# A two-layer gated attention and feed-forward kernel: eight low parts and two scalings move between engines, and the work between the layers is ordered anew

## The chip, the cores and the metric

The kernel runs on the 8 cores of one Trainium2 chip. Each core takes 2 of the 16 sequences, 512 tokens in all, and no core waits for another. The metric is the device time of the slowest core in microseconds (us). Before the change it is 371.73 us, the median of 3 runs (371.62 to 372.55).

## The reference

Two layers, each a cross attention and a feed-forward part, all added to the running `x` through tanh gates. The change touches the end of layer 0's feed-forward part (weights and activations rounded in blocks of 32 to FP8) and everything up to the start of layer 1's feed-forward part (weights of 4 bits).

```python
def _L0_ffn_ref(x, gate_w, up_w, down_w):          # _mx_dequant: blocks of 32, scale = max/448, rounded to fp8
    gate = _mx_dequant(x2d) @ _mx_dequant(gate_w).T
    up   = _mx_dequant(x2d) @ _mx_dequant(up_w).T
    h = jax.nn.silu(gate) * up
    out = _mx_dequant(h) @ _mx_dequant(down_w).T
...
def _L1_xattn_ref(Z, kv, decay, W_in, b_in, W_out, b_out, gamma, beta):
    summary = jnp.mean(proj, axis=1, keepdims=True)  # one row for each sequence
    y = Z + summary
    return (y - mu) / jnp.sqrt(var + LN_EPS) * gamma + beta
def _L1_ffn_ref(x, gate_up_packed, gate_up_scales, down_packed, down_scales):
    w_gu = _dequant_fp4(gate_up_packed, gate_up_scales, GROUP_SIZE)   # one scale for 128 inputs
    h = jax.nn.silu(gate) * up
    y = jnp.einsum('bsi,hi->bsh', h, w_down)
    return y / rms
...
x = x + jnp.tanh(g_ffn[0]) * _L0_ffn_ref(_layernorm(x, axis=-1), ...)
x = x + jnp.tanh(g_xattn[1]) * _L1_xattn_ref(_layernorm(x, axis=-1), ctx_2048, ...)
x = x + jnp.tanh(g_ffn[1]) * _L1_ffn_ref(_layernorm(x, axis=-1), ...)
```

## The kernel before, in words

Every engine has its program written out by hand; the order of the Python statements in an engine's block is the order of its instructions, and semaphores are the only tie between engines. The 512 tokens are four tiles of 128 tokens. Products run in a format of which one operand holds only part of a float32, so each operand is kept as a high part and a low part (the value less its high part), and `split_matmul` makes three products of 512 columns of them (high by high, high by low, low by high; line 65 of the profile).

**An item.** Layer 0's feed-forward works on items of 128x512: 48 tiles of weights (`w`, numbers 0 to 47), 4 of `x`, and 16 hidden tiles (`h`, here h0 to h15, one for each pair of a block of 512 inner features and a token tile). Each item passes through a chain over all engines: DVE takes maxima, scales and inverses and scales the values (`maxima`, `scales_of`, `inverses`, `scaled_values`), ACT takes `absolute`, DVE `round_`, ACT `rounder`, POOL the two steps of `back` (lines 894 and 896), PE turns the tile into bank 7 (`turn_item`), ACT writes the high part (`high`), and the low part is either a subtraction on DVE (`low` of DVE, line 581: bank less high part) or, for the items in `low_by_pe`, one product more on PE that takes the high part off the bank (`remainder`) and a copy on ACT (`low` of ACT, line 1094). A bank of turned values is free only once the low part is written: the next turn waits for it.

**The tail of layer 0.** Up to slot `T0` - 1 (64) a loop over slots sets the order. Then come the lines that are written out: unit u (`gate(u)`, `up(u)`, `down(u)`, 12 products each) for the last four hidden tiles, h12 to h15 (`LATE`, numbered q = 0 to 3 in `quantise(q)`, `hidden_of[q]`, `mix_order[q]`). In DVE's program `hidden(u)` is silu times up, and `quantise(q)` is `hidden` and the chain up to the scaled values. Into the same stretch falls the third sub-layer for each token tile q: `add_y`, three times `statistics` (mean and variance) with `rstd_of(q, k)` on POOL, `add_summary`, `times_gamma`, `add_mixed` on DVE, `shift_x` on POOL, `normed3` on ACT, then the turn `turn3(q)`, `x3_high(q)` on ACT and `x3_low(q)` on DVE (line 673).

**Layer 1's feed-forward.** 14 steps (`steps`): the inner features come in 11 blocks of 128; blocks 0, 1 and 2 are done first for the first two token tiles (steps 0 to 2, 256 columns), then for the other two (steps 3 to 5), and the other eight for all four (512 columns). A step is 8 pairs of products (`products(i, which)`), whose banks ACT (`first_scaled`, `up_first`, `up_part`) and DVE (`gate_group`, `up_group`) empty with the scales; then silu, the product, its high and low part, and `down3(i)`, issued two steps later. Steps 0 to 2 need `x3_low` of q = 0 and 1, step 3 needs all four. DVE's tables `early`, `amid` and `beside` put the rest of tiles 2 and 3 between the groups of steps 0 to 2. PE takes its instructions strictly in the order written.

## Time and profile before

| | |
|---|---|
| median of 3 runs | 371.73 us (371.62 to 372.55) |
| the profiled execution's own time | 373.61 us |
| its span on the slowest core, core 7 | 371.8 us |
| spans of the eight cores | 365.2 to 371.8 us |
| busy: PE, DVE, ACT, POOL | 86%, 85%, 62%, 60% |

In the trace, the steps of the chain have lines: 554 to 575 and 581 DVE, 1072, 1077, 1090, 1094 ACT, 894 and 896 POOL, 1313 the turns, 1331 a remainder, 65 the products of three, 1427 the products of layer 1. The trace calls the 4-bit tiles fp_..., the turned `x` of both layers xT_..., and the input of `turn3` x_quantised, since the tiles share their space. "[1.50 <-DVE hT_lo L581]" behind a row says that the engine sat idle for 1.50 us before it, until that instruction released it. The page's row of the granted TensorE clock and its row of PE's busy tenths, both in 40 slices of the span (9.3 us each), read:

```profile
PE   1779868899599999999999998987377799999983
PEclk9988995679899999999999999999876899999998
```

Slices 26 to 32 (from 242 us) hold the stretch between the layers.

### The profile page before, as it was taken

The page shows a single profiled execution, that of the slowest core. Times are in us where ns is not written, and L with a number is a line of the kernel's source. Part 1 is how long each engine was busy: PE and PEld are TensorE (multiplying, and loading weights), DVE is VectorE, ACT ScalarE, POOL GpSimd, SP SyncE. Part 2 cuts the span into 40 slices and gives each one's busy share as a digit, 9 for nine tenths or more (in the row PEclk, how much of TensorE's full clock was granted, in tenths as well). Part 3 has the DMA queues.
Part 4 walks back from the last instruction along what each step waited for, and adds up shares of the span by engine and source line. Part 5 has one row for each costly group of instructions (what it writes and reads, how often), then busy time and mean ns, then how long its engine had stood idle before and what let it go on. Part 6 is the DMA issues. An engine that isn't in the chain of part 4 may idle for free. (4 is left out here: it accounts for less than half of the span.)

```text
span 371.8 us, 5049 instructions; the slowest of 8 cores (365.2 to 371.8 us)
## 1 busy us (share of the span) xinstructions
PE 319.1 (86%) x1430; PEld 244.6 (66%) x1430; DVE 317.9 (85%) x647; ACT 229.5 (62%) x409; POOL 224.6 (60%) x244
## 2 busy tenths in 40 slices
PE   1779868899599999999999998987377799999983
PEld 0667646765477777777777776765265677687862
DVE  2879997779989999999999987889859699999873
ACT  2697865565567777787767874324223468677732
POOL 3766936646678887888877984454635311434343
PEclk9988995679899999999999999999876899999998
DMA  5992221100123722132221100110000102321003
GB/s 161 285 313 100 70 62 28 31 29 28 43 72 86 244 58 76 65 87 61 70 69 58 30 0 0 38 36 2 0 2 0 35 1 57 51 62 47 0 0 115
DMA packets 15188, 23.89 MB, mean 64 GB/s; under 512 B 2101, under 2 KB 5941, under 8 KB 15160
## 3 DMA queue, kind: packets, MB, share of 16 engines
q1 hardware_dynamic: 15160, 23.57, 21.7%
q8 instruction: 12, 0.20, 0.2%
q14 instruction: 16, 0.13, 0.1%
HBM read 22.51 MB, written 1.05 MB: 63 GB/s over the span
## 5 line engine op out<-in xcount | busy, mean ns | idle before, releaser
L894 POOL TENSOR_TENSOR w_tiles<-w_tiles,rounders 128x512 f32<-128x512 f32 x48 | 55.9, 1164 | 34.1 <-ACT rounders L1077 33.8
L65 PE MATMUL bank<-mx_weights_hi,xT_hi 128*128 128x512 f32 x128 | 55.5, 434 | 0.0
L896 POOL TENSOR_TENSOR w_tiles<-w_tiles,mx_scales 128x512 f32<-128x512 f32 x48 | 50.4, 1049 | 3.8
L65 PE MATMUL bank<-mx_weights_lo,xT_hi 128*128 128x512 f32 x128 | 52.0, 406 | 0.0
L65 PE MATMUL bank<-mx_weights_hi,xT_lo 128*128 128x512 f32 x128 | 51.8, 405 | 0.0
L1077 ACT ACTIVATE rounders<-w_tiles 128x512 bf16<-128x512 f32 x48 | 30.2, 630 | 24.4 <-DVE w_tiles L575 24.4
L1072 ACT ACTIVATE rounders<-bank 128x512 bf16<-128x512 f32 x68 | 40.2, 591 | 7.3 <-DVE bank L569 7.2
L65 PE MATMUL bank<-mx_weights_hi,hT_hi 128*128 128x512 f32 x96 | 40.3, 420 | 4.3 <-DVE hT_lo L581 2.8
L920 POOL TENSOR_TENSOR up_sums<-up_sums,up_parts 128x512 f32<-128x512 f32 (+1 forms) x14 | 15.0, 1069 | 40.8 <-DVE fp_words L611 30.8
L1313 PE MATMUL bank<-identity,w_tiles 128*128 128x128 f32 x192 | 31.1, 287 | 9.2 <-DVE hT_lo L581 4.3
L65 PE MATMUL bank<-mx_weights_hi,hT_lo 128*128 128x512 f32 x96 | 38.4, 400 | 0.0
L65 PE MATMUL bank<-mx_weights_lo,hT_hi 128*128 128x512 f32 x96 | 38.1, 397 | 0.0
L1313 PEld LDWEIGHTS bank<-identity,w_tiles 128*128 128x128 f32 x192 | 23.6, 146 | 20.8 <-issue 11.2
L554 DVE TENSOR_REDUCE bank<-w_tiles 128x16 f32<-128x512 f32 x48 | 32.9, 686 | 3.9 <-DMA w_tiles<-in_w_tiles 3.9
L1090 ACT ACTIVATE mx_weights_hi<-bank 128x512 fp32r<-128x512 f32 x48 | 28.4, 591 | 11.9 <-PE bank L1313 10.6
L575 DVE SCALAR_TENSOR_TENSOR w_tiles<-rounders,bank 128x512 f32<-128x512 bf16 x48 | 32.5, 678 | 2.8 <-ACT rounders L1072 2.8
L569 DVE TENSOR_TENSOR bank<-w_tiles,bank 128x512 f32<-128x512 f32 x48 | 32.9, 685 | 0.0
L688 DVE SCALAR_TENSOR_TENSOR w_tiles<-bank,group_scales,w_tiles 128x512 f32<-128x512 f32 (+1 forms) x42 | 26.4, 629 | 4.9 <-ACT w_tiles L1131 2.9
L65 PEld LDWEIGHTS bank<-mx_weights_hi,xT_lo 128*128 128x128 f32 x128 | 24.9, 194 | 6.1
L65 PEld LDWEIGHTS bank<-mx_weights_hi,xT_hi 128*128 128x128 f32 x128 | 25.2, 197 | 4.8 <-issue 0.9
L65 PEld LDWEIGHTS bank<-mx_weights_lo,xT_hi 128*128 128x128 f32 x128 | 25.0, 196 | 4.2
L1427 PE MATMUL bank<-xT_hi,mx_weights_hi 128*128 128x512 f32 x64 | 26.0, 406 | 0.5 <-DVE w_tiles L688 0.4
(154 smaller groups left out, 813.9 us busy)
## 6 DMA issues: line engine op xcount, KB each, us to landing
w_tiles<-in_w_tiles SPq DMA_DIRECT2D x48, 256.0 KB, 2.6
fp_words<-in_fp_packed SPq DMA_DIRECT2D x11, 192.0 KB, 2.4
fp_scales_bc<-in_fp_down_scales SPq DMA_DIRECT2D x11, 128.0 KB, 3.1
x_residual<-in_x SPq DMA_DIRECT2D x2, 512.0 KB, 6.1
ctx_tiles<-in_ctx SPq DMA_DIRECT2D x2, 512.0 KB, 9.3
ctx_transposed<-in_ctxT SPq DMA_DIRECT2D x2, 512.0 KB, 12.1
W_inT_sb<-in_W_inT SPq DMA_DIRECT2D x1, 1024.0 KB
W_outT_sb<-in_W_outT SPq DMA_DIRECT2D x1, 1024.0 KB
```

Of the source, the lines that this page charges most:

```text
L65: mm = pe.matmul(out, stationary[a], moving[b], start=first and n == 0, stop=last and n == 2)
L554: dve.tensor_reduce(maxima_of(n), blocks_of(n), AX.X, ALU.max, apply_absolute_value=True).then_inc(maxima_ready, 1)
L569: dve.tensor_tensor(values_bank(n)[:].rearrange("p (k i) -> p k i", i=BLOCK), blocks_of(n), inverse_of(n).unsqueeze(2).to_broadcast([P, NS ...
L575: dve.scalar_tensor_tensor(out=source(n), in0=A[:, n % NA], scalar=ROUNDER_MIN, in1=values_bank(n)[:], op0=ALU.max, op1=ALU.add).then_inc( ...
L688: dve.scalar_tensor_tensor(out=h, in0=group_bank(i, g)[:, 0:width(i)], scalar=group_s[:, steps[i][0], g:g + 1], in1=h, op0=ALU.mult, op1=A ...
L894: pool.tensor_tensor(v, v, A[:, n % NA], ALU.subtract).then_inc(unrounded, 1)
L896: pool.tensor_tensor(blocks, blocks, scale[:, n % NSC].unsqueeze(2).to_broadcast([P, NS, BLOCK]), ALU.mult).then_inc(dequantised, 1)
L1072: act.activation(A[:, n % NA], values_bank(n)[:], ACT.Abs, scale=ROUNDER_GAIN).then_inc(abs_ready, 1)
L1077: act.activation(A[:, n % NA], source(n), ACT.Copy).then_inc(rounder_ready, 1)
L1090: act.activation(parts(n)[0], pT[:].rearrange("p (k i) -> p k i", i=P), ACT.Copy).then_inc(hi_ready, 1)
L1313: mm = pe.matmul(target[:, k * P:(k + 1) * P], src[:, k * P:(k + 1) * P], ident[:], is_transpose=True, start=k == 0 or not more, stop=k == ...
L1427: mm = pe.matmul(group_bank(i, g)[:, 0:width(i)], w, X3T[part][:, k, columns(i)], start=part == 0, stop=part == 1)
```

## The change

Four more items have their low part made by PE and ACT: w46, w47, h12 and h14 (`turned_in[T0 - 1][1]`, `last_w`, `index[("h", LATE[0])]`, `index[("h", LATE[2])]`); so have all four `x3_low`, by the new `remainder3` and ACT's `x3_low`. The two scalings of `gamma` and `beta` by the gate go from DVE to ACT. DVE thus gives up ten instructions, PE gets eight products of 512 columns, ACT ten activations. The order of PE, DVE, ACT and POOL from slot 64 to step 3 is written anew: turns and remainders stand between blocks of products instead of between whole units, the codes of the first three 4-bit blocks are made before h13's chain (blocks 0 and 1) and right behind its rounding (block 2), and tile 2 and 3's vector work moves forward.

```diff
+    low_by_pe |= {turned_in[T0 - 1][1], last_w, index[("h", LATE[0])], index[("h", LATE[2])]}
...
-            def x3_low(q):
-                dve.wait_ge(x3hi_ready, q + 1)
-                dve.tensor_tensor(X3T[1][:, :, at], turned3_bank(q)[:].rearrange("p (k i) -> p k i", i=P), X3T[0][:, :, at].bitcast(F32),
-                                  ALU.subtract).then_inc(x3lo_ready, 1)
...
-            for s in range(T0):
+            for s in range(T0 - 1):
                 slot(s)
...
                 maxima(n)
-                low(hidden_of[q - 1])
+                if q == 0:
+                    low(turned_in[T0 - 1][0])
...
             add_y(final_sum[0])
             statistics(0, 0)
+            low(hidden_of[1])
             add_summary(0)
             statistics(0, 1)
+            times_gamma(0)
             quantise(2)
...
-            early = {1: [lambda: add_mixed(2), lambda: add_summary(3), lambda: norm_stats(2, 2), lambda: norm_stats(3, 1),
-                         lambda: norm_mean_var(2, 2), lambda: norm_mean_var(3, 1)]}
-            amid = {0: [lambda: add_y(final_sum[3]), lambda: statistics(3, 0), lambda: times_gamma(2)],
-                    1: [lambda: times_gamma(3)]}
+            amid = {0: [lambda: add_mixed(2), lambda: statistics(2, 2), lambda: add_summary(3)],
+                    1: [lambda: add_mixed(3)]}
             beside = {
-                1: [lambda: add_mixed(3), lambda: statistics(3, 2), lambda: fp4_value(HB - 1)],
-                2: [lambda: x3_low(2), lambda: x3_low(3)]}
+                0: [lambda: statistics(3, 1), lambda: times_gamma(3)],
+                1: [lambda: statistics(3, 2), lambda: fp4_value(HB - 1)]}
...
+            def gated(affine):
+                act.activation(affine, affine, ACT.Copy, scale=gates[:, 1:2]).then_inc(affine_ready, 1)
+            def x3_low(q):
+                act.wait_ge(remainder3_ready, q + 1)
+                act.activation(X3T[1][:, :, t * P:(t + 1) * P], turned3_bank(q)[:].rearrange("p (k i) -> p k i", i=P),
+                               ACT.Copy).then_inc(x3lo_ready, 1)
...
+            beside = {1: [lambda: x3_high(2), lambda: x3_low(2)],
+                      2: [lambda: x3_high(3), lambda: fp4_value_high(HB - 1), lambda: x3_low(3)]}
...
+            def remainder3(q):
+                pe.wait_ge(x3hi_ready, q + 1)
+                pe.matmul(turned3_bank(q)[:], minus_ident[:], X3T[0][:, :, t * P:(t + 1) * P], start=False, stop=True,
+                          skip_group_check=True).then_inc(remainder3_ready, 1)
...
-            turn3(0)
-            down(LATE[2])
+            up(LATE[3], (0, 1, 2))
+            turn_item(hidden_of[2])
+            up(LATE[3], (3,))
+            remainder(hidden_of[2])
+            down(LATE[2])
+            turn3(0)
+            remainder3(0)
             turn_item(hidden_of[3])
-            down(LATE[3], (0, 1))
+            down(LATE[3])
             turn3(1)
-            down(LATE[3], (2, 3))
+            remainder3(1)
             for i in range(NSTEP + 2):
                 if i < NSTEP:
-                    products(i, (0, 1, 2, 3))
+                    products(i, (0, 1, 2, 3, 4, 5, 6, 7))
...
+                if i == HB - 2:
+                    turn3(2)
+                    remainder3(2)
```

PE, at the end of layer 0, before: the last product of `up(15)`, the turn of h14, `turn3(0)`, then `down(14)`. Bank 7's items are h_quantised, a turned tile of layer 1 is x_quantised.

```order
L65 MATMUL bank<-mx_weights_hi,xT_lo 128x512
L1313 MATMUL bank<-identity,h_quantised 128x128 x4
L1313 MATMUL bank<-identity,x_quantised 128x128 x4
L65 MATMUL bank<-mx_weights_hi,hT_hi 128x512
L65 MATMUL bank<-mx_weights_lo,hT_hi 128x512
L65 MATMUL bank<-mx_weights_hi,hT_lo 128x512
```

PE, the same place now: the last products of `down(14)`, `turn3(0)`, `remainder3(0)` (line 1412), the turn of h15, then `down(15)`.

```order
L65 MATMUL bank<-mx_weights_lo,hT_hi 128x512
L65 MATMUL bank<-mx_weights_hi,hT_lo 128x512
L1327 MATMUL bank<-identity,x_quantised 128x128 x4
L1412 MATMUL bank<-xT_hi,minus_identity 128x512
L1327 MATMUL bank<-identity,h_quantised 128x128 x4
L65 MATMUL bank<-mx_weights_hi,hT_hi 128x512
```

`turn3(0)` has gone behind `down(14)`, and a product that waits for `x3_high(0)` stands between it and the turn of h15.

ACT, before, from `normed3(0)` to `normed3(1)`.

```order
L1115 ACTIVATE x_quantised<-x_residual,minus_mean_rstd,rstd 128x512
L1121 ACTIVATE xT_hi<-bank 128x4x128
L1072 ACTIVATE rounders<-bank 128x512
L1077 ACTIVATE rounders<-h_quantised 128x512
L1101 ACTIVATE fp_hi<-fp_words 128x1024
L1090 ACTIVATE hT_hi<-bank 128x512
L1115 ACTIVATE x_quantised<-x_residual,minus_mean_rstd,rstd 128x512
```

ACT, the same place now.

```order
L1117 ACTIVATE x_quantised<-x_residual,minus_mean_rstd,rstd 128x512
L1064 ACTIVATE rounders<-bank 128x512
L1069 ACTIVATE rounders<-h_quantised 128x512
L1123 ACTIVATE xT_hi<-bank 128x4x128
L1111 ACTIVATE xT_lo<-bank 128x4x128
L1082 ACTIVATE hT_hi<-bank 128x512
L1117 ACTIVATE x_quantised<-x_residual,minus_mean_rstd,rstd 128x512
```

`x3_high(0)` has gone behind the two activations of h15's chain, the low part is new, and the 4-bit codes of block 2 have gone forward, out of this piece.

DVE, before, in steps 0 and 1 of layer 1: the groups 2 and 3 of step 0, the table `early`, then group 1 of step 1 and `times_gamma(3)`.

```order
L688 SCALAR_TENSOR_TENSOR w_tiles<-bank,group_scales,w_tiles 128x256
L666 SCALAR_TENSOR_TENSOR x_residual<-x_quantised,rstd,x_residual 128x512
L651 SCALAR_TENSOR_TENSOR x_quantised<-x_residual,rstd,summary_bc 128x512
L637 BN_STATS ln_stats<-x_residual 128x6
L637 BN_STATS ln_stats<-x_quantised 128x6
L643 BN_AGGR mean_var<-ln_stats 128x2 x2
L688 SCALAR_TENSOR_TENSOR w_tiles<-bank,group_scales,w_tiles 128x256
L699 SCALAR_TENSOR_TENSOR up_sums<-bank,group_scales,up_sums 128x256
L658 SCALAR_TENSOR_TENSOR x_quantised<-x_quantised,mean_var,gamma_bc 128x512
```

DVE now, from group 1 of step 0 (both its rows first).

```order
L678 SCALAR_TENSOR_TENSOR w_tiles<-bank,group_scales,w_tiles 128x256
L689 SCALAR_TENSOR_TENSOR up_sums<-bank,group_scales,up_sums 128x256
L670 SCALAR_TENSOR_TENSOR x_residual<-x_quantised,rstd,x_residual 128x512
L639 BN_STATS ln_stats<-x_residual 128x6
L645 BN_AGGR mean_var<-ln_stats 128x2
L653 SCALAR_TENSOR_TENSOR x_quantised<-x_residual,rstd,summary_bc 128x512
L678 SCALAR_TENSOR_TENSOR w_tiles<-bank,group_scales,w_tiles 128x256
```

`add_mixed(2)` and `add_summary(3)` (lines 666 and 651, now 670 and 653) have gone forward from behind step 0's last group to behind its first; `add_y` of tile 3, which stood there, has gone ahead of step 0.

## Rows read from the trace of the kernel before

**Rows 1.** The spans and granted clocks of the cores: the slowest and the fastest.

```profile
core 6: 365.2 us, clock 0.951
core 7: 371.8 us, clock 0.933
```

**Rows 2.** Core 7 by stretches: us, length, busy time and (x) instructions, clock, DMA, GB/s.

```profile
260.00:297.00 37.00, 24.11 (x102) 19.18 (x101) 28.54 (x54) 12.73 (x25) 18.18 (x31) 0.77 0.03 9
297.00:372.00 75.00, 66.08 (x294) 51.38 (x293) 63.62 (x119) 46.43 (x80) 25.59 (x27) 0.98 0.16 41
```

**Rows 3.** PE in order of time: start us, us, engine, line, operation [idle before].

```profile
221.94 0.40 PE L1331 MATMUL bank<-mx_weights_hi,minus_identity 128*128 128x512 f32 x1
...
225.25 0.63 PE L1313 MATMUL bank<-identity,w_tiles 128*128 128x128 f32 x4 [1.50 <-DVE hT_lo L581]
...
237.15 0.50 PE L65 MATMUL bank<-mx_weights_hi,hT_hi 128*128 128x512 f32 x1
237.48 0.39 PE L65 MATMUL bank<-mx_weights_lo,hT_hi 128*128 128x512 f32 x1
237.71 0.40 PE L65 MATMUL bank<-mx_weights_hi,hT_lo 128*128 128x512 f32 x1
...
249.96 0.50 PE L65 MATMUL bank<-mx_weights_hi,hT_hi 128*128 128x512 f32 x1 [0.95 <-DVE hT_lo L581]
...
255.62 0.60 PE L1313 MATMUL bank<-identity,h_quantised 128*128 128x128 f32 x4
258.02 0.66 PE L1313 MATMUL bank<-identity,x_quantised 128*128 128x128 f32 x4 [1.80 <-ACT x_quantised L1115]
```

**Rows 4.** PE from h15's turn to step 3.

```profile
266.56 0.66 PE L1313 MATMUL bank<-identity,h_quantised 128*128 128x128 f32 x4 [4.49 <-POOL h_quantised L896]
268.74 0.80 PE L65 MATMUL bank<-mx_weights_hi,hT_hi 128*128 128x512 f32 x1 [1.52 <-DVE hT_lo L581]
269.34 0.63 PE L65 MATMUL bank<-mx_weights_lo,hT_hi 128*128 128x512 f32 x1
269.76 0.63 PE L65 MATMUL bank<-mx_weights_hi,hT_lo 128*128 128x512 f32 x1
...
274.45 0.28 PE L1427 MATMUL bank<-xT_hi,fp_hi 128*128 128x256 f32 x1
...
279.31 0.35 PE L1427 MATMUL bank<-xT_hi,fp_hi 128*128 128x256 f32 x1 [2.42 <-DVE w_tiles L688]
...
295.09 0.50 PE L65 MATMUL bank<-fp_hi,hT_hi 128*128 128x512 f32 x1 [0.95 <-DVE hT_lo L712]
...
296.59 0.28 PE L1427 MATMUL bank<-xT_hi,fp_hi 128*128 128x256 f32 x1
```

**Rows 5.** DVE: gamma's scaling, h15's chain, its low part, `x3_low(1)`, two `add_mixed`.

```profile
230.27 0.48 DVE L678 TENSOR_SCALAR gamma_bc<-gamma_bc,tanh_gates 128x512 f32<-128x512 f32 x1
...
252.28 0.74 DVE L666 SCALAR_TENSOR_TENSOR x_residual<-x_quantised,rstd,x_residual 128x512 f32<-128x512 f32 x1
...
256.99 0.68 DVE L542 TENSOR_TENSOR h_quantised<-h_quantised,bank 128x512 f32<-128x512 f32 x1
...
261.26 0.68 DVE L575 SCALAR_TENSOR_TENSOR h_quantised<-rounders,bank 128x512 f32<-128x512 bf16 x1
...
265.64 1.42 DVE L666 SCALAR_TENSOR_TENSOR x_residual<-x_quantised,rstd,x_residual 128x512 f32<-128x512 f32 x1
...
268.03 0.66 DVE L581 TENSOR_TENSOR hT_lo<-bank,hT_hi 128x512 fp32r<-128x512 f32 x1
...
273.19 0.69 DVE L673 TENSOR_TENSOR xT_lo<-bank,xT_hi 128x512 fp32r<-128x512 f32 x1 [0.69 <-ACT xT_hi L1121]
```

**Rows 6.** ACT: a low part from PE's remainder, `normed3(2)`.

```profile
222.38 0.60 ACT L1094 ACTIVATE mx_weights_lo<-bank 128x512 fp32r<-128x512 f32 x1 [0.26 <-PE bank L1331]
...
284.68 0.81 ACT L1115 ACTIVATE x_quantised<-x_residual,minus_mean_rstd,rstd 128x512 f32<-128x512 f32 x1 [3.55 <-POOL minus_mean_rstd L934]
```

**Rows 7.** POOL: the two steps of `back(h15)`.

```profile
263.91 1.15 POOL L894 TENSOR_TENSOR h_quantised<-h_quantised,rounders 128x512 f32<-128x512 f32 x1
265.14 1.37 POOL L896 TENSOR_TENSOR h_quantised<-h_quantised,mx_scales 128x512 f32<-128x512 f32 x1
```

123 lines of the change are left out of this document (69 added, 54 removed).

## The prediction

> **What bounds the kernel now.** I read the page first, then the cores, then the stretches, then each engine in order of time. The page's busy shares say little: PE and DVE are both near 85%. The stretches say more [rows 2]. From 297 us to the end PE is busy for 66.08 of 75 us at clock 0.98, and the chain that ended last is there almost all PE. From 260 to 297 PE is busy for 24.11 of 37 us and the clock is 0.77: this is the stretch between the layers, and here no engine is full (DVE 28.54 of 37). So the end of the kernel is set by the moment at which layer 1's step 3 starts on PE, 296.59 us on core 7 [rows 4], plus a rest of some 75 us that the change leaves alone. The question is how much earlier step 3 starts.
>
> The order of time on PE shows where the stretch loses [rows 3, 4]: 1.50 us before w46's turn, 0.95 before `down(13)`, 1.80 before `turn3(0)`, 4.49 before h15's turn (it waits for POOL's `back`), 1.52 before `down(15)`, 2.42 inside step 1. These are waits for a chain that runs over all engines: DVE, ACT, DVE, ACT, POOL, PE, ACT, DVE. Core 7 is the slowest by 6.6 us against core 6 [rows 1]; the other cores show the same holes in this stretch, and core 7 is late already when it comes there. So what is won there is won by the slowest core too.
>
> **The prices.** A product of 512 columns costs 0.23 us from start to start (237.48 to 237.71), and 0.42 us at the lower clock (269.34 to 269.76) [rows 3, 4]. A remainder has the length of such a product (0.40 against 0.39) [rows 3], so I take 0.23 or 0.42 for it. A low part costs DVE 0.66 to 0.69 [rows 5] and ACT 0.60 [rows 6]. DVE gives up eight of these and two scalings of 0.48: 8 x 0.68 + 2 x 0.48 = 6.4 us. PE gets 8 x 0.23 = 1.8 us, ACT some 10 x 0.6 = 6 us, where it is busy for 12.73 of 37 us [rows 2]. None of these sums is the gain: the gain is what the chain makes of it. I walk it in four pieces, with these durations and the old gaps between them.
>
> **Piece 1, up to `down(12)` (237.15 us).** The 1.50 us before w46's turn are filled with two blocks of `down(10)` (six products, 1.4 us). Against this stand three remainders (0.7 us), and the one of w47 waits: on ACT its high part is queued behind `silu(13)`, which waits for the end of `gate(13)`, while PE needs it one block later; silu, high part and hand-over are some 1.3 us, one block of `up(13)` covers 0.7, so PE stands for about 0.6. Net +0.2 us, bounds -0.7 and +1.5. The scalings of gamma and beta on ACT lie beside products and are needed only by `times_gamma(0)`: nothing. I put piece 1 at 0.2.
>
> **Piece 2, up to h15's turn (266.56).** h13 is turned before `up(14)`, not behind it, so its low part is ready when `down(13)` comes: the 0.95 us go. `turn3(0)` no longer stands before `down(14)`: its 1.80 us go, and a wait of about 0.8 comes for h14's low part (turn, high part, one remainder, low part, with only one block of `up(15)`, 0.7 us, in between). `up(15)` ends 1.2 us earlier, at about 254.6. DVE before started `hidden(15)` at 256.99, though `up(15)` was issued before h14's turn at 255.62 and ended with it, at about 255.8 [rows 3, 5]: it had `codes(2)` and the statistics of tiles 0 and 1 in front. Now the codes lie further ahead, in DVE's waiting time for `up(13)` and behind h13's rounding, and a low part less is in the chain; `hidden(15)` starts at about 255.1. From there to `round_` it was 4.3 us (261.26); now `statistics(1, 1)` and `times_gamma(1)` stand in it instead of two low parts and an `add_summary`, which is even: about 259.3. Rounding 0.68, `rounder` 0.63, and POOL is free: before, `back(h15)` started at 263.91 because `shift_x(1)` and `rstd_of(1, 1)` were ahead of it and late [rows 7]; now both are done by 259.5. 260.7 + 2.5 = 263.2 us for h15's turn, 3.4 us earlier. The bounds: only the 0.95 and the 1.2 (2.0), or all of it and no wait for h14's low part (4.2).
>
> One thing here is new and not free: `remainder3(0)` stands between `turn3(0)` and h15's turn, and waits for `x3_high(0)`, which stands on ACT behind `rounder(h15)`. That ends at 260.7, so the remainder comes at 261.4, while h15's tile is ready at 263.2: 1.8 us of cover, and then it costs nothing. Were POOL faster or ACT later by that much, it would cost what is beyond.
>
> **Piece 3, up to the first product of layer 1 (274.45).** From h15's turn to `down(15)` it was 2.18 us (266.56 to 268.74) [rows 4]; DVE's `low(h15)` stands behind `statistics(2, 0)`, which is done by then: 265.3. Then 12 products. Before, they ran at the lower clock, after a hole of 6 us with one turn in it, and the hole is still there (two short pieces of PE work from 258.6 to 265.3). At the lower clock they end at 265.3 + 12 x 0.42 = 270.4, at the full one at 268.1. Behind them there is now nothing to cover the end: `turn3(1)` (0.7 at the lower clock), high part 0.6, remainder 0.4, low part 0.6, with hand-overs 2.9 us, where before `down(15)`'s second half hid the turn and `x3_low(1)` (273.19). The first product then comes at 273.3, 1.1 us earlier than before; at the full clock at 270.5, 3.9 earlier. I take the lower clock, since what PE did before it is alike: 1.1 us. So of the 3.4 us of piece 2 this piece gives back 2.3.
>
> **Piece 4, the steps 0 to 2 (22.14 us from 274.45 to 296.59).** The hole of 2.42 us in step 1 stays: between group 1 and group 2 of step 0 DVE has `add_mixed(2)`, `statistics(2, 2)`, `add_summary(3)` where it had `add_y`, `statistics(3, 0)`, `times_gamma(2)`, three 128x512 operations either way. What goes is behind it. Before, `normed3(2)` held ACT until 284.68, after a wait of 3.55 us for POOL [rows 6], since `add_mixed(2)` came behind step 0; ACT's `up_part(1)` and silu stood behind it. Now `add_mixed(2)` is done some 4 us earlier in the step and `normed3(2)` waits for nothing. DVE further has two low parts less (1.2 us), and `add_summary(3)`, `times_gamma(3)` lie earlier. Walking the groups: step 1's last group ends 9.8 us after the first product, `product(0)` 10.1, h's high part 10.5, `x3_high(2)` 11.1; then `remainder3(2)` lets PE start step 2 at 11.3, though its banks were free at about 9.3: a new hole of 2 us. Step 2's groups on DVE start at 12.8 (before 15.9), `down3(0)` at 14.1, `turn3(3)` 15.5, `remainder3(3)` 16.8, `down3(1)` 17.0, step 3 at 18.4. That is 3.7 us less, at the full clock. PE's work on this path (half of step 2, two `down3`, a turn and two remainders) is about 6 us at the lower clock and 3 at the full one; before, the clock was low in parts of it too (`down3(0)`), but full in `down3(1)` at 295.09. I take off 0.6 for that: 3.1 us. Bounds 0.7 (lower clock all through) and 3.7.
>
> **The sum.** 1.1 + 3.1 = 4.2 us (the pieces 1 and 2 are contained in the 1.1). The profiled execution would go from 373.61 to 369.4, of which the span of 371.8 to 367.6; the runs' median is 1.88 us below the profiled execution, and 371.73 - 4.2 = **367.5 us**. Less than 0.3%, 1.1 us, counts as no change.
>
> A place where a rule speaks against the change: `add_mixed` took 0.74 us at 252.28 but 1.42 at 265.64, where POOL's second step of `back(h15)` ran from 265.14 [rows 5, 7]. By the Trainium skill, SBUF — State Buffer, Who interferes with whom, a VectorE instruction with two SBUF inputs and a GpSimd one that reads SBUF exclude each other for a whole instruction, and one with at most one SBUF input is not touched. By that rule, the low parts that leave DVE (a bank and a high part) are the ones that never suffered, and those that stay, `add_mixed`, `times_gamma`, `product`, do, which is why it is a rival below.
>
> **The rivals.**
> *A, the clock stays up* in `down(15)` and in steps 0 to 2. PE's holes before 259 us are smaller (0.25, 0.6, 0.8 instead of 1.50, 0.95, 1.80). Gain 3.9 + 3.7 = 7.6: 364.1 us. Against it: the hole from 258.6 to 265.3 is as before.
> *B, little arrives.* The lower clock through all of steps 0 to 2 (0.7 instead of 3.1) leaves 1.1 + 0.7 = 1.8 us: 369.9. Or DVE's all-SBUF operations meet POOL's: in step 0 and 1 `add_mixed(2)`, `add_mixed(3)`, `times_gamma(3)`, `product(0)` lie beside `shift_x(3)` and `add_parts`, each with a possible 0.68 us (1.42 - 0.74): 4 x 0.68 = 2.7 off 4.2 leaves 1.5: 370.2. Both together would be a loss of 0.9, 372.6; what of B gains less than 1.1 us I count as no change, at about 371.5. For B: before, only some of such operations were long. Against: before had them too.
> *C, slower: PE stands at the remainders.* PE takes them in order, and each of the four `remainder3` waits for a high part that ACT has behind other work; in step 1 for `product(0)`, `h3_high(0)` and `x3_high(2)`, in step 2 for `normed3(3)`, silu and `h3_high(1)`, which need POOL's `rstd_of(3, 2)` in front of `add_parts(1)`. I have 2.0 us for the first and 1.3 for the second. If POOL's or ACT's order makes each of them 3 us longer, 6 us are lost against 4.2: 373.5 us. It decides from a standing of 4 us per remainder. For it: `normed3(2)` stood for 3.55 us in just such a queue before [rows 6]. Against: its source comes earlier now.
> *D, the change moves the waits and nothing else*: h15's chain is set by the same five hand-overs, 371.7.
>
> **Chances.** The forecast's own case (a gain of 3 to 6 us) 0.42; A 0.14; B with more than 1.1 us gained 0.18; B's rest and D, no change, 0.12; C 0.14. Faster 0.74, same 0.12, slower 0.14. The range: with A at its lower end and the no-change cases at its upper one, 364.0 to 372.0 us leaves out most of C and the far end of A.
>
> **What would show it.** Piece 1: `down(12)` starts within 0.5 us of where it was against w46's turn, and PE waits for ACT's high part of w47. Piece 2: no wait before `down(13)`; h15's turn waits for POOL, and starts some 38 us after w46's (before 41.3). Piece 3: after `down(15)` PE waits twice, for `x3_high(1)` and `x3_low(1)`, and the granted clock tells whether it is 1.1 or 3.9. Piece 4: `normed3(2)` with no wait for POOL, a wait of 2 us at `remainder3(2)`, and 18.4 to 21 us from the first product to step 3. It is wrong if `remainder3(0)` is what h15's turn waits for, or if the steps 0 to 2 take over 22 us.

## The result and the profile after

The changed kernel takes 372.64 us, the median of 20 runs (370.75 to 379.1), the kernel before 371.4 us beside it (20 runs). The ratio of the runs is 1.0033, with an interval of 1.0018 to 1.0048: the change makes the kernel 0.33% **slower**, about 1.2 us. The prediction of 367.5 us, with a range of 364.0 to 372.0, is wrong in its direction and by 5 us. Some executions of every kernel here fall into a slower state of the chip, at 378 us and more; they count in the medians and ranges, and not in the ratios. The profiled execution has a span of 369.8 us on its slowest core, core 3, and its cores lie between 366.8 and 369.8, where before they lay between 365.2 and 371.8 [rows 1].

From the page of the changed kernel, DVE's busy tenths in 40 slices of the span and the tenths of the granted TensorE clock in them:

```profile
DVE  2879997789989999999999987887658399999873
PEclk9989998589899999999999999999666799999998
```

Slices 28 to 31 (counted from 0; 259 to 296 us) are the stretch between the layers. Before, the clock read 8, 7, 6, 8 there and now it reads 6, 6, 6, 7; DVE, busy for 8 or 9 tenths nearly everywhere else, has 6, 5, 8 and 3. The stretches of core 3 say the same in microseconds:

```profile
260.00:297.00 37.00, 26.84 (x108) 21.63 (x108) 21.32 (x47) 13.84 (x28) 16.10 (x28) 0.68 0.03 9
297.00:370.00 73.00, 64.01 (x282) 49.75 (x280) 62.24 (x116) 45.67 (x78) 25.59 (x27) 0.98 0.14 42
```

Against [rows 2] DVE's busy time between the layers went from 28.54 to 21.32 us: VectorE did give up its work. PE's is 26.84 us instead of 24.11, at a clock of 0.68 instead of 0.77. Over all eight cores DVE's was 28.0 to 29.2 us and is now 21.2 to 23.5, PE's was 24.1 to 28.1 and is now 26.0 to 27.8, and the clock was 0.77 to 0.82 and is now 0.68 to 0.82: three cores of the changed kernel have a clock as before, and five a lower one. The stretch behind is as before.

PE of core 3 in order of time, the rows that answer to [rows 3] and [rows 4]:

```profile
222.68 0.63 PE L1327 MATMUL bank<-identity,w_tiles 128*128 128x128 f32 x4
...
228.65 0.50 PE L1345 MATMUL bank<-mx_weights_hi,minus_identity 128*128 128x512 f32 x1 [0.48 <-ACT mx_weights_hi L1082]
...
234.49 0.39 PE L65 MATMUL bank<-mx_weights_hi,hT_hi 128*128 128x512 f32 x1
...
252.18 0.66 PE L1327 MATMUL bank<-identity,h_quantised 128*128 128x128 f32 x4 [0.57 <-POOL h_quantised L888]
...
253.15 0.40 PE L65 MATMUL bank<-mx_weights_hi,xT_lo 128*128 128x512 f32 x1
...
259.93 0.51 PE L1412 MATMUL bank<-xT_hi,minus_identity 128*128 128x512 f32 x1 [1.74 <-ACT xT_hi L1123]
262.24 1.11 PE L1327 MATMUL bank<-identity,h_quantised 128*128 128x128 f32 x4 [1.81 <-POOL h_quantised L888]
264.77 0.79 PE L65 MATMUL bank<-mx_weights_hi,hT_hi 128*128 128x512 f32 x1 [1.41 <-DVE hT_lo L583]
265.36 0.63 PE L65 MATMUL bank<-mx_weights_lo,hT_hi 128*128 128x512 f32 x1
265.79 0.63 PE L65 MATMUL bank<-mx_weights_hi,hT_lo 128*128 128x512 f32 x1
...
270.05 1.05 PE L1327 MATMUL bank<-identity,x_quantised 128*128 128x128 f32 x4
271.80 0.51 PE L1412 MATMUL bank<-xT_hi,minus_identity 128*128 128x512 f32 x1 [0.69 <-ACT xT_hi L1123]
272.99 0.38 PE L1447 MATMUL bank<-xT_hi,fp_hi 128*128 128x256 f32 x1 [0.69 <-ACT xT_lo L1111]
...
285.29 0.80 PE L1412 MATMUL bank<-xT_hi,minus_identity 128*128 128x512 f32 x1 [3.12 <-ACT xT_hi L1123]
```

The first row is w46's turn, 252.18 is h14's, 253.15 the last product of `up(15)`, 262.24 h15's turn. All landmarks below are counted from w46's turn, so that kernels and cores can be compared (where a core's record of that turn is missing, it is aligned by h14's). The waits that the change was to remove are gone or smaller: nothing before `down(13)`, 1.81 us instead of 4.49 before h15's turn. In their place PE stands 1.74 us at `remainder3(0)`, 1.41 before `down(15)`, and 3.12 at `remainder3(2)` (285.29; 2.4 to 3.15 over the cores). `down(15)` and `down3(0)` of step 2 run in between at the lower clock: 0.43 us apart (265.36 to 265.79, and 289.30 to 289.73), where products of this width are 0.23 apart at the full one [rows 3].

The landmarks of each kernel on PE, in us behind w46's turn, lowest and highest of the eight cores; the clock is that of 258 to 296 us:

| kernel | h15's turn | `down(15)` | first product of layer 1 | step 3 | PE's end | clock |
|---|---|---|---|---|---|---|
| before | 41.0 to 41.3 | 43.5 to 44.0 | 48.7 to 49.9 | 69.9 to 71.3 | 138.8 to 140.2 | 0.76 to 0.82 |
| predicted (core 7) | 38.0 | 40.1 | 48.1 | 67.1 | | |
| after | 39.55 | 41.9 to 42.1 | 48.8 to 50.3 | 69.4 to 72.0 | 138.05 to 140.75 | 0.69 to 0.82 |

The gain of some 1.5 us at h15's turn (1.4 to 1.8) is there on every core; at the first product it is gone. Core 1 of the changed kernel shows that the clock is what took it:

```profile
264.50 0.80 PE L65 MATMUL bank<-mx_weights_hi,hT_hi 128*128 128x512 f32 x1 [1.41 <-DVE hT_lo L583]
265.09 0.63 PE L65 MATMUL bank<-mx_weights_lo,hT_hi 128*128 128x512 f32 x1
265.52 0.63 PE L65 MATMUL bank<-mx_weights_hi,hT_lo 128*128 128x512 f32 x1
...
267.81 0.40 PE L65 MATMUL bank<-mx_weights_hi,hT_lo 128*128 128x512 f32 x1
268.05 0.40 PE L65 MATMUL bank<-mx_weights_hi,hT_hi 128*128 128x512 f32 x1
...
271.20 0.38 PE L1447 MATMUL bank<-xT_hi,fp_hi 128*128 128x256 f32 x1 [0.69 <-ACT xT_lo L1111]
```

Same program, same wait of 1.41 us, but here the clock rises in the middle of `down(15)`: the products go from 0.43 to 0.24 us apart, and the first product comes 6.70 us after `down(15)`, where core 3 needs 8.22.

### The profile page after: what moved, and what is told of

It reads as the page before. It is cut to its first block and busy times, and to the rows that moved or that the text cites. A ratio compares the mean times of both kernels' runs of the same rounds, so it can differ in the third digit from the quotient of the medians.

```text
span 369.8 us, 5065 instructions; the slowest of 8 cores (366.8 to 369.8 us)
## 1 busy us (share of the span) xinstructions
PE 319.6 (86%) x1438; PEld 244.9 (66%) x1438; DVE 310.2 (84%) x637; ACT 235.6 (64%) x419; POOL 226.4 (61%) x244
## 5 line engine op out<-in xcount | busy, mean ns | idle before, releaser
L1069 ACT ACTIVATE rounders<-w_tiles 128x512 bf16<-128x512 f32 x48 | 30.3, 630 | 24.1 <-DVE w_tiles L577 24.1
L912 POOL TENSOR_TENSOR up_sums<-up_sums,up_parts 128x512 f32<-128x512 f32 (+1 forms) x14 | 15.2, 1089 | 39.8 <-DVE fp_words L613 30.6
```

The source lines that it names most:

```text
L1069: act.activation(A[:, n % NA], source(n), ACT.Copy).then_inc(rounder_ready, 1)
```

## The experiments

My theory after the result was that the new order is good and the clock takes it back: PE stands in the new places, and what follows each stand runs at the lower clock. The first rival was that the tail or the steps alone lose, by their waits.

### Each half of the change alone

`e1_new_tail_old_steps` has the new order up to the first product of layer 1, and in steps 0 to 2 the order of before, `x3_low(2)` and `x3_low(3)` on DVE. Its core, in DVE's and in PE's program, against the changed kernel (each entry of the tables is a lambda, which is left out here):

```diff
-            times_gamma(2)
-            add_y(final_sum[3])
-            statistics(3, 0)
-            amid = {0: [add_mixed(2), statistics(2, 2), add_summary(3)], 1: [add_mixed(3)]}
+            early = {1: [add_mixed(2), add_summary(3), norm_stats(2, 2), norm_stats(3, 1), ...]}
+            amid = {0: [add_y(final_sum[3]), statistics(3, 0), times_gamma(2)], 1: [times_gamma(3)]}
...
-                    products(i, (0, 1, 2, 3, 4, 5, 6, 7))
-                if i == HB - 2:
-                    turn3(2)
-                    remainder3(2)
+                    products(i, (0, 1, 2, 3))
+                if i == HB - 1:
+                    turn3(2)
+                    down3(i - 2, 0)
```

ACT and POOL have the old order there too. `e2_old_tail_new_steps` is the other way round: before's tail with the steps of the changed kernel.

> The changed kernel up to the first product of layer 1, and the old order of steps 0 to 2 (x3_low of tiles 2 and 3 on DVE, no remainder3(2) and (3), add_y(3), statistics(3, 0) and times_gamma(2) inside step 0). Theory S (the loss is in the steps: PE stands 3.12 us at remainder3(2), against 2.0 forecast, and runs step 2 at the lower clock): the tail's gain of up to 1.9 us at down(15) survives, 0.3 to 1.5 us faster than before, 370 to 371.2. Theory T (the loss is in the tail: three waits behind one another at the end of down(15), and the low clock in it): no faster than the changed kernel, 371.8 to 373.

> The other half: layer 0's tail as before, steps 0 to 2 as changed (x3_low of tiles 2 and 3 from PE and ACT, all eight pairs in a row, both down3 behind them). DVE has times_gamma(2), add_y(3), statistics(3, 0) ahead of step 0. Theory S: 0.5 to 2 us slower than before, 372 to 373.5, with a wait of about 3 us at remainder3(2). Theory T: as before or up to 1.5 us faster, 370 to 371.5.

`e1_new_tail_old_steps`: 372.1 us, ratio 0.9997 (0.9970 to 1.0024). h15's turn at 39.55 on seven cores and at 40.6 on core 5, the first product at 48.8 to 50.3, step 3 at 70.1 to 71.5. `e2_old_tail_new_steps`: 372.67 us, ratio 0.9993 (0.9964 to 1.0022); a stand of some 3.1 us at `remainder3(2)`, step 3 at 70.5 to 72.0. So e1 fell where Theory T had it and e2 where Theory S had it, and neither theory is the whole. By their times neither half gains and neither loses: the new tail wins 1.5 us up to h15's turn and hands nothing on. The landmarks of e2 are less kind than its ratio: six of its cores reach step 3 at 72.0, where seven of before's are there by 71.0 and only core 7 comes at 71.3.

One number in e1 is worth more than its ratio. Its steps 0 to 2 take 21.23 to 21.26 us on every core, though the clock of the cores differs, 0.73 to 0.82. Where the lower clock fell in these executions, DVE bound the old steps and they did not feel it. In e2 the new steps take 21.13 and 21.16 on two cores and 22.70 to 22.73 on the other six: with DVE relieved, PE is on the path, and PE feels the clock.

The old steps are not proof against it everywhere. In the trace of before, seven cores take 21.13 to 21.27 us for them and core 7 takes 22.14. Its PE in step 2:

```profile
291.38 0.63 PE L65 MATMUL bank<-fp_hi,hT_hi 128*128 128x512 f32 x1
291.80 0.63 PE L65 MATMUL bank<-fp_lo,hT_hi 128*128 128x512 f32 x1
```

Here `down3(0)` runs at 0.42 us from product to product, 16.9 us behind the first product of layer 1. Core 6 runs the same products 0.23 apart (285.56 to 285.79) and reaches step 3 in 21.18 us from its first product. In e1 no core had the lower clock later than 15.1 us behind its first product. So it matters in which part of the steps the lower clock falls, and core 7, the core that the prediction was read from, had it in the dear one.

### Taking away the stand at `remainder3(2)`

`e3_later_remainder`, against the changed kernel:

```diff
-                    products(i, (0, 1, 2, 3, 4, 5, 6, 7))
-                if i == HB - 2:
-                    turn3(2)
-                    remainder3(2)
+                    products(i, (0, 1, 2, 3))
+                    if i == HB - 1:
+                        remainder3(2)
+                    products(i, (4, 5, 6, 7))
+                if i == HB - 2:
+                    turn3(2)
```

> The changed kernel with remainder3(2) moved behind the first four pairs of step 2, whose banks come free earlier than x3_high(2) is written. Theory S: the standing of 3.12 us shrinks to some 2 (the wait for g_summed stays), 0.5 to 1.5 us faster than the changed kernel: 371.2 to 372.2. Theory T or a clock that sets all: within 0.4 us of the changed kernel's 372.6.

372.0 us, ratio 0.9991 (0.9967 to 1.0015), step 3 at 69.3 to 71.3. By the median that is inside Theory S's range, and the ratio is 0.4% below the changed kernel's 1.0033, measured in another batch of runs. The trace shows no shorter steps: they take 20.6 to 22.0 us, in the changed kernel 20.6 to 21.7, and `remainder3(2)` comes 12.3 us behind the first product in both. PE stands only 0.53 us at the remainder itself (core 3), but what it waits for, the chain over DVE, POOL and ACT, is as long as it was. What makes e3's ratio the better one this run does not show; e11 below repeats the edit with the clock held up, and there it loses.

### Keeping the clock up

`e4_fill` puts idle products of 512 columns where PE stands, into banks that are free at that time and overwritten later; the only other change is a wait for `silu_ready` before the first of them, so that their bank is free. They are 6 and 6 around `remainder3(0)`, 5 behind h15's turn, 6 behind step 0, 11 before `remainder3(2)`, 2 in step 2:

```diff
+            def fill(bank_, n):
+                for _ in range(n):
+                    pe.matmul(bank_[:], minus_ident[:], W[1][1][:, 0, 2 * D:], start=True, stop=True)
...
             turn3(0)
+            pe.wait_ge(silu_ready, NU)
+            fill(pR[0], 6)
             remainder3(0)
+            fill(pR[0], 6)
             turn_item(hidden_of[3])
+            fill(pR[0], 5)
             down(LATE[3])
...
+                if i == 0:
+                    fill(pT, 6)
                 if i == HB - 2:
                     turn3(2)
+                    fill(pT, 11)
                     remainder3(2)
+                if i == HB - 1:
+                    fill(pT, 2)
```

`e5_before_fill` does the same to the kernel before, at its own stands (7, 16 and 6 products in the tail, 8, 5 and 4 in the steps). `e6_fill_tail_only` and `e7_fill_steps_only` are halves of e4.

> The changed kernel with products that nobody reads (minus identity by a weight tile, 512 columns) in PE's waits: 6 before remainder3(0), 6 before h15's turn, 5 before down(15), 6 behind step 0, 11 before remainder3(2), 2 before down3(0). They take the place of idle time only. Theory C (the lower clock takes what the order won): granted clock near 1.00 in down(15) and steps 0 to 2, down(15) 2.3 us shorter and the steps 1 to 3 us shorter, in all 2 to 5 us faster than the changed kernel: 368 to 370.5. If the waits alone set the time: 372.6 to 373.5, the filling products delaying a little.

> The kernel before, with the same idle products in its own waits: 7 before turn3(0), 16 before h15's turn, 6 before down(15), 8 and 5 in step 1, 4 in step 2. It tells what the new order is worth when the clock is held up in both. Theory O (the clock was all, the orders are equal): within 0.7 us of the changed kernel with its filling products, 367.4. Theory N (the new order is worth something and the low clock hid it): 369 to 370.5, slower than that one by 1.5 to 3 us, faster than before by 1.5 to 3.

> The changed kernel with filling products in layer 0's tail alone (6 before remainder3(0), 6 before h15's turn, 5 before down(15)). down(15) at the full clock: the first product of layer 1 some 3 us earlier (46.9 us behind w46's turn, before 48.8 to 50.3). If each stretch pays for itself: 369 to 370.5. If the clock of the steps depends on the tail too, near e4's 367.4.

> The changed kernel with filling products in the steps alone (6 behind step 0, 11 before remainder3(2), 2 before down3(0)). The steps take 20 us, as in e4, and down(15) stays at the lower clock. If each stretch pays for itself: 370.5 to 371.5, and the two gains add up to e4's 5 us.

| kernel | us | ratio to before | first product | step 3 | PE's end | clock |
|---|---|---|---|---|---|---|
| e4, after, filled | 367.42 | 0.9858 (0.9824 to 0.9892) | 46.95 | 66.9 | 135.6 | 0.96 to 1.00 |
| e6, tail only | 368.56 | 0.9900 (0.9864 to 0.9936) | 46.95 | 67.5 to 68.6 | 136.2 to 137.3 | 0.82 to 0.91 |
| e7, steps only | 370.52 | 0.9959 (0.9940 to 0.9979) | 48.7 to 50.3 | 68.7 to 70.2 | 137.4 to 138.9 | 0.82 to 0.91 |
| e5, before, filled | 370.75 | 0.9963 (0.9940 to 0.9986) | 47.9 | 69.15 | 138.05 | 0.96 to 1.00 |

e7 came inside its range. e4 gained a little more than Theory C's 5 us, and e6 lies just below its range of 369 us and more. e5 is 1.4 us faster than before where Theory N had 1.5 to 3, and 3.3 slower than e4 where it had at most 3; Theory O is out.

PE of e4's core 3 in order of time (L1417 are the idle products):

```profile
257.32 1.64 PE L1417 MATMUL bank<-mx_weights_lo,minus_identity 128*128 128x512 f32 x6
259.32 0.49 PE L1412 MATMUL bank<-xT_hi,minus_identity 128*128 128x512 f32 x1 [0.36 <-ACT xT_hi L1123]
...
261.64 0.66 PE L1327 MATMUL bank<-identity,h_quantised 128*128 128x128 f32 x4 [0.44 <-POOL h_quantised L888]
...
263.71 0.50 PE L65 MATMUL bank<-mx_weights_hi,hT_hi 128*128 128x512 f32 x1 [0.24 <-DVE hT_lo L583]
266.58 0.60 PE L1327 MATMUL bank<-identity,x_quantised 128*128 128x128 f32 x4
...
269.06 0.39 PE L1451 MATMUL bank<-xT_hi,fp_hi 128*128 128x256 f32 x1 [0.69 <-ACT xT_lo L1111]
...
277.97 2.81 PE L1417 MATMUL bank<-mx_weights_lo,minus_identity 128*128 128x512 f32 x11
281.36 0.51 PE L1412 MATMUL bank<-xT_hi,minus_identity 128*128 128x512 f32 x1 [0.59 <-ACT xT_hi L1123]
```

From `down(15)` (263.71) to the turn behind it (266.58) are 2.87 us; core 3 of the changed kernel took 5.28 for the same (264.77 to 270.05). The first product comes 3.3 us earlier than on that core (46.97 for 50.31 behind w46's turn), and all cores now agree within 0.12 us at the end, where the changed kernel's lie 2.7 apart. In the stretches, e4 first:

```profile
258.00:296.00 38.00, 32.22 (x166) 24.71 (x165) 26.87 (x59) 17.92 (x38) 17.63 (x30) 1.00 0.04 9
```

and core 3 of the changed kernel:

```profile
258.00:296.00 38.00, 26.09 (x104) 20.84 (x102) 22.32 (x47) 14.90 (x30) 17.41 (x30) 0.69 0.03 9
```

Clock 1.00 against 0.69. Here is the verdict on the change. With the clock held up in both, the new order is 0.9858 against 0.9963, some 1% faster, and its PE ends at 135.6 instead of 138.05: 2.4 us. Of these 0.95 come in the tail (first product at 46.95 instead of 47.9) and 1.3 in the steps (19.95 us instead of 21.25), the rest behind step 3. The old steps take 21.25 us in e5 at the full clock and took the same in e1 at 0.73 to 0.82. Without the fills, the lower clock costs the old order 0.8 to 2.2 us (138.8 to 140.2 against 138.05) and the new one 2.4 to 5.1 (138.05 to 140.75 against 135.6). Against the changed kernel (1.0033) the fill of the tail gives 1.3%, that of the steps 0.7% and both together 1.7%: the two halves add up to 2.1%, which is more than the whole by no more than the intervals allow.

### A control: the same fills with two columns

The idle products could have helped by something else than the clock. `e9_tiny_fill` has as many of them, in the same places, with 2 columns each:

```diff
-                    pe.matmul(bank_[:], minus_ident[:], W[1][1][:, 0, 2 * D:], start=True, stop=True)
+                    pe.matmul(bank_[:, 0:2], minus_ident[:], W[1][1][:, 0, 2 * D:2 * D + 2], start=True, stop=True)
```

> Control for e4: the same number of idle products in the same places, but of 2 columns instead of 512, so that PE's order and its waits are e4's and its work is not. If e4 gained by the granted clock, the gain goes: 371.8 to 373.5 us, granted clock 0.69 to 0.82 between the layers as in the changed kernel. If e4 gained by something else in the order (an earlier wait for silu, the weights kept in the array): near 367.4.

372.22 us, ratio 1.0011 (0.9989 to 1.0033); the clock is 0.69 to 0.82, the first product comes at 48.7 to 50.3 and step 3 at 69.5 to 72.25, all as without any fill. Core 5 of it:

```profile
258.00:296.00 38.00, 30.60 (x137) 26.39 (x138) 22.08 (x47) 14.67 (x30) 16.63 (x28) 0.69 0.03 9
```

PE's records claim 30.6 us busy, nearly as much as in e4, at a clock of 0.69. That is what was expected if the clock is the cause. So the gain of e4 goes with the clock, and with nothing that the mere presence of instructions or the wait on `silu_ready` brings.

### What sets h14 and h15

h15's turn was to come 38 us behind w46's and comes at 39.55 in the changed kernel and in e4 too, so the clock is not what holds it. DVE of the changed kernel, core 3:

```profile
235.01 1.60 DVE L621 SCALAR_TENSOR_TENSOR fp_values<-fp_words,fp_scales_bc 128x512 f32<-128x512 fp8e5 x1
...
237.97 1.57 DVE L613 SCALAR_TENSOR_TENSOR fp_words<-fp_words,fp_magnitudes 128x384 int32<-128x384 int32 x1
...
252.99 0.75 DVE L653 SCALAR_TENSOR_TENSOR x_quantised<-x_residual,rstd,summary_bc 128x512 f32<-128x512 f32 x1 [1.29 <-POOL rstd L922]
253.66 0.68 DVE L544 TENSOR_TENSOR h_quantised<-h_quantised,bank 128x512 f32<-128x512 f32 x1
...
258.05 0.68 DVE L577 SCALAR_TENSOR_TENSOR h_quantised<-rounders,bank 128x512 f32<-128x512 bf16 x1
```

and POOL of the same core:

```profile
234.53 1.53 POOL L898 TENSOR_TENSOR fp_lo<-fp_values,fp_hi 128x512 fp32r<-128x512 f32 x1 [5.96 <-ACT fp_hi L1098]
...
237.96 1.17 POOL L886 TENSOR_TENSOR h_quantised<-h_quantised,rounders 128x512 f32<-128x512 f32 x1 [1.90 <-ACT rounders L1069]
...
259.47 1.59 POOL L886 TENSOR_TENSOR h_quantised<-h_quantised,rounders 128x512 f32<-128x512 f32 x1 [0.61 <-ACT rounders L1069]
```

`fp4_value(1)` takes 1.60 us beside POOL's 1.53 and stands in front of h13's rounding; the last part of `codes(2)` takes 1.57 beside POOL's `back` of h13. Elsewhere they take 0.69 and 0.56. Three edits on top of e4, each a change of order on DVE alone but for one line of ACT's that follows the codes in `e10_fill_codes_later`. `e8_fill_value_later`:

```diff
-            fp4_value(1)
             round_(hidden_of[1])
+            fp4_value(1)
             codes(2)
```

`e10_fill_codes_later`:

```diff
             round_(hidden_of[1])
-            codes(2)
...
             statistics(1, 0)
+            codes(2)
             add_summary(1)
```

`e12_fill_hidden_first`:

```diff
-            times_gamma(0)
             quantise(2)
-            add_mixed(0)
+            times_gamma(0)
             round_(hidden_of[2])
+            add_mixed(0)
             statistics(0, 2)
```

And `e11_fill_later_remainder` is the edit of e3 with the fills of e4, 11 of them divided into 5 and 6.

> e4's kernel with fp4_value(1) behind h13's rounding instead of ahead of it. In the changed kernel fp4_value(1) took 1.60 us beside POOL's fp4_low(0), 0.69 alone, and h13's rounding and turn came later by that. If that wait is on the path: h13's turn 0.7 to 1.5 us earlier and 0.3 to 1.2 us faster than e4 (366.2 to 367.1). If the slack of DVE before hidden(14) takes it: within 0.3 us of e4.

> e4 with the codes of block 2 moved out of DVE's full stretch: codes(2) from behind h13's rounding to the place where DVE idles for 1.29 us before add_summary(1), and ACT's fp4_codes(2) behind normed3(0). Moving fp4_value(1) alone only moved the wait for the port on to the next all-SBUF operations. If DVE's stretch from 236 to 246 us is the path (three integer operations, 2.3 us with the wait, before add_y(0) and low(h13)): hidden(14) and h15's turn 0.5 to 1.5 us earlier, 366.0 to 367.0. If another wait takes their place (add_summary(1) late): within 0.3 us of e4.

> e4 with remainder3(2) behind the first four pairs of step 2, as in e3, and the filling products moved accordingly (5 behind turn3(2), 6 before remainder3(2)). At the full clock the standing at remainder3(2) is what is left of the steps' 20 us against the 18.4 forecast. If it is on the path: steps 0.4 to 1 us shorter, 366.4 to 367.1. If step 2 waits for x3_low(2) on ACT anyway (first_scaled(2) is queued behind it): within 0.3 us of e4.

> The changed kernel with the idle products of e4_fill, and in DVE's program `times_gamma(0)` and `add_mixed(0)` each stand one place later: `quantise(2)`, `times_gamma(0)`, `round_` of h14, `add_mixed(0)`. In e4_fill `hidden(14)` starts at 244.49 us on core 3, directly behind `times_gamma(0)` (243.80), and `up(14)` has ended by then. Theory (h14 is late because its `hidden` is queued on DVE behind the third sub-layer's operations, not because of the operations that run longer beside POOL): `hidden(14)` starts 0.7 to 0.9 us earlier, h14 is turned at 28.7 us behind w46's turn instead of 29.5, h15 follows at 38.8 instead of 39.55, and the end comes at 134.8 instead of 135.6: some 363.2 us on the scale on which e4_fill's spans are 363.4 to 364.8, a ratio to before of about 0.984. Rival (h15 is bound by POOL's two statistics in front of `add_summary(1)`, which wait for something else): h14 moves by 0.8 and h15 by less than 0.3, ratio as e4_fill, 0.986. Rival 2 (`hidden(14)` waits for PE, not for DVE's queue): nothing moves.

| kernel | ratio to before | h13's turn | h14's | h15's | steps 0 to 2 | PE's end |
|---|---|---|---|---|---|---|
| e4 | 0.9858 (0.9824 to 0.9892) | 17.8 | 29.5 | 39.55 | 19.95 | 135.6 |
| e8 | 0.9905 (0.9873 to 0.9937) | 17.35 | 29.6 | 39.65 | 19.95 | 135.7 |
| e10 | 0.9886 (0.9847 to 0.9925) | 17.6 | 29.3 | 39.6 | 19.95 | 135.7 |
| e11 | 0.9904 (0.9873 to 0.9935) | 17.8 | 29.5 | 39.55 | 20.55 | 136.2 |
| e12 | 0.9895 (0.9862 to 0.9928) | 17.8 | 28.75 | 39.25 | 19.95 | 135.3 |

The ratios of these five do not differ by more than their intervals; the landmarks, which agree within some 0.2 us over the cores of each kernel, decide. The profiled spans of e8, e10 and e12 are 362.0 to 366.1 us. e10's ratio rests on three executions only. e8 and e10 came out by their second theory, that another wait takes the place of the first; e11 missed both of its own.

In e8 h13 is turned 0.45 us earlier, and h14 not at all. DVE's rows of e8 tell why:

```profile
236.10 0.90 DVE L621 SCALAR_TENSOR_TENSOR fp_values<-fp_words,fp_scales_bc 128x512 f32<-128x512 fp8e5 x1
236.92 1.39 DVE L601 TENSOR_SCALAR fp_words<-fp_words,nibble_shifts 128x384 int32<-128x384 int32 x1
238.35 1.09 DVE L608 TENSOR_SCALAR fp_magnitudes<-fp_words 128x384 int32<-128x384 int32 x1
239.47 0.56 DVE L613 SCALAR_TENSOR_TENSOR fp_words<-fp_words,fp_magnitudes 128x384 int32<-128x384 int32 x1
```

and beside them `back` of h13 on its POOL:

```profile
236.93 1.17 POOL L886 TENSOR_TENSOR h_quantised<-h_quantised,rounders 128x512 f32<-128x512 f32 x1 [0.48 <-ACT rounders L1069]
238.17 1.05 POOL L888 TENSOR_TENSOR h_quantised<-h_quantised,mx_scales 128x512 f32<-128x512 f32 x1
```

The wait for POOL has only moved on: two operations that take 0.41 and 0.36 in the changed kernel (237.13 and 237.57 there) now take 1.39 and 1.09, and the one that took 1.57 takes 0.56. The sum of the four, 3.94 us, is the same in both. By the Trainium skill, SBUF — State Buffer, Who interferes with whom, `tensor_scalar` can take both of VectorE's ports, and then it and GpSimd exclude each other; these two rows agree with it: each ends just behind an operation of POOL. They have a single SBUF input, so the prediction's short form of the rule, that such an operation is not touched, was too wide. In e10 the codes are away from that place and DVE idles for 2.38 us before h13's low part instead: h14 still comes at 29.3. h13 is late there by the 1.59 us that `fp4_value(1)` takes beside POOL, as in e4, and no run makes the moves of e8 and e10 together; so each of the two delays is shown to be free by itself, and the pair is not tested. What does move h14 is e12. There `hidden(14)` starts at 243.64 instead of e4's 244.49 (core 3 of each), and h14's turn comes 0.73 us earlier. But h15's gains only 0.3, and the first of these rows of e12's DVE is the reason:

```profile
252.15 0.75 DVE L653 SCALAR_TENSOR_TENSOR x_quantised<-x_residual,rstd,summary_bc 128x512 f32<-128x512 f32 x1 [1.10 <-POOL rstd L922]
252.82 0.68 DVE L544 TENSOR_TENSOR h_quantised<-h_quantised,bank 128x512 f32<-128x512 f32 x1
```

`hidden(15)` is queued behind `add_summary(1)`, which waits 1.10 us for POOL's `rstd_of(1, 0)`. POOL's first step of that, in e12:

```profile
251.25 0.22 POOL L918 TENSOR_SCALAR var_eps<-mean_var 128x1 f32<-128x1 f32 x1 [0.56 <-DVE mean_var L645]
```

POOL had itself been idle for 0.56 us, until DVE's `statistics(1, 0)` was done. So in e12 the 1.10 us are the way from DVE to POOL and back (two small operations and the hand-overs), which DVE spends idle in front of `hidden(15)`; in the changed kernel, with 1.29 us, POOL's `back` of h14 adds a little. Theory and first rival of e12 were each half right: DVE's queue sets h14, and the wait for POOL, with DVE's own statistics behind it, sets h15. e11 loses 0.6 us in the steps: with PE kept busy, the later remainder only delays `x3_low(2)`, so what e3 tried to remove was no loss in itself.

The best ratio is e4's, 0.9858 of the time of before, against 1.0033 for the change as it is. By its trace e12 (0.9895) ends 0.3 us earlier than e4, less than their times can tell apart.

## Why the prediction was wrong

**Piece 1 was right.** `down(12)` starts 11.81 us behind w46's turn (234.49 - 222.68), before 11.90; predicted was 0.2 later. PE waits for ACT's high part of w47, 0.48 us for the 0.6 predicted.

**Piece 2 had the right waits and was too large by 1.6 us.** No wait before `down(13)`, h15's turn waits for POOL, `remainder3(0)` is not what it waits for. But h15's turn comes at 39.55 and not at 38.0. The step that failed is "`hidden(15)` starts at about 255.1", which is 29.85 behind w46's turn: it starts at 30.98 (253.66). Two things hold it there. On PE, `up(15)` was to end 1.2 us earlier than before, at 29.35; its last block stands behind h14's turn, which waits for POOL until 29.5, so its last product ends at about 30.9 (253.15 and 0.40), 0.3 us later than before. On DVE, `hidden(15)` stands behind an `add_summary` that waits 1.29 us for POOL. I had looked only at h15's own chain: h14's `hidden` stood behind three operations of the third sub-layer, and e12, which moves one of them, turns h14 0.73 us earlier and h15 0.3. I had also let the codes vanish in DVE's waiting time without pricing them beside POOL's operations; they are long there, but e8 and e10 show that neither of the two long ones by itself holds up h15. The last half microsecond is added in the chain: rounding starts at 35.4 instead of 34.05 and POOL's first step takes 1.59 instead of 1.15 [rows 7].

**Piece 3 was right in its mechanism, and gained nothing all the same.** From `down(15)` to the first product I had 8.0 us at the lower clock; core 3 took 8.22, core 1, whose clock rose in between, 6.70. Both waits, for `x3_high(1)` and `x3_low(1)`, are there with 0.69 us each. From h15's turn to `down(15)` it was 2.53 instead of 2.1: the turn itself ran at the lower clock, 1.11 us for 0.66 [rows 4]. So the 1.1 us that I had left after this piece were used up by piece 2's shortfall, and on the cores like core 3 the first product is later than before.

**Piece 4 is the term that decided.** I had 19.0 us for steps 0 to 2; the changed kernel takes 20.6 to 21.7, before 21.1 to 22.1. Two steps of it failed, and its base was a special case. The first is the walk: `remainder3(2)` was to come 11.3 us after the first product and comes at 12.3 on core 3 at the lower clock (285.29 - 272.99) and at 12.3 in e4 at the full one (281.36 - 269.06). It comes at 12.3 on all cores of both kernels, so the clock has no part in it. It is a chain on DVE, ACT and POOL, in which `add_mixed(3)` waits 0.89 us for POOL, and PE stands for 3.12 us where I had 2.0. DVE's row of it in the changed kernel, core 3:

```profile
282.04 0.75 DVE L670 SCALAR_TENSOR_TENSOR x_residual<-x_quantised,rstd,x_residual 128x512 f32<-128x512 f32 x1 [0.89 <-POOL rstd L922]
```

The second is "I take off 0.6 for that", the price of the lower clock. Behind `remainder3(2)` core 3 needs 9.4 us to step 3, and e4 7.7, for which I had 7.1 (18.4 less 11.3). So the clock costs 1.7 us there and not 0.6; over the cores it costs 0.6 to 1.8, and only core 1 paid what I had put. I had argued that "before, the clock was low in parts of it too". That was true of the rows and wrong as an argument: DVE bound the old steps, as their 21.25 us at either clock in e1 and e5 show, and a slow PE was hidden behind it on all of before's cores but core 7. The change took DVE off the path and put PE on it, and with that the price of the clock came due. At the full clock the whole piece is 19.95 us (predicted 18.4). And the 22.14 us that I took 3.7 and 0.6 from were core 7's, with its lower clock in step 2: the other seven cores took 21.13 to 21.27, so about 0.9 us of the forecast gain was there for core 7 alone.

**The sum for core 3.** Against the 67.1 us that I had for step 3, h15's turn is 1.6 late, `down(15)` a further 0.4, the first product 0.2 and the steps 2.7 (1.0 for the walk up to the remainder, 0.6 behind it, 1.1 more for the clock): 4.9 us, which is where step 3 comes, at 72.0. That e4 reaches step 3 at 66.9, close to the 67.1, is luck: it has the full clock, which the forecast had only in part, and that makes up for the late h15 and the longer walk.

`normed3(2)` starts without a wait for POOL, as predicted, where it had waited 3.55 us [rows 6].

**The rivals.** Nearest to what came is rival B with its "both together": a loss of 0.9, "372.6". The number is right by luck, for only its first half happened. The lower clock through much of steps 0 to 2 did: its 0.7 us for them is near the 0.4 to 0.5 between the ranges before and after. The 2.7 us for DVE's operations beside POOL's did not: `add_mixed(2)` and its like in steps 0 and 1 take 0.72 to 0.77 us. The operations that are long beside POOL's are those of the 4-bit decoding in the tail, and no run shows that they cost h15 anything. In the place of the 2.7 us stand piece 2's shortfall and the longer walk of piece 4. I had named the sum and then given B its chance with gains of 1.1 us and more, and with none. Rival C named the remainders' stand; it is there, 2.4 to 3.15 us, below the 4 from which C decides. It costs nothing by itself at the full clock, as e11 shows, which moves the remainder and loses 0.6 us. Rival A, the clock up, is what e4 makes of the kernel: predicted a gain of 7.6 us, measured against before in PE's end 3.2 to 4.6.

What stays open is why the cores of one execution come into this stretch with different clocks, 0.69 on four cores of the changed kernel and 0.82 on two, though their landmarks before it are the same within 0.03 us up to h15's turn. No run here separates that. That it is the clock which makes them end 2.7 us apart is shown, by e4, in which they end together.

## What to carry to other kernels

Taking work off the engine that binds a stretch puts the next one on the path, and its price has to be read at the clock which that engine is granted there. For TensorE this means that a stretch which loses a wait of one engine and gains three short stands of PE can gain nothing, and that idle products of full width in these stands may be worth more than the change. They cost nothing where PE stands anyway: in e4 it still waits 0.24 to 0.59 us behind them. When the base of a forecast is one core's trace, the other cores tell whether it is the usual one. And when work is moved into another engine's waiting time, the queue behind it on its own engine has to be walked for each chain that passes, not for the last one alone.
